# A relational graph layer on one core: narrower column ranges per edge tile, merged products, and four smaller edits

**Profiler page.** The page is one execution under the profiler, slowest core; times in us unless marked ns, Lnnn a source line. Parts: engine busy times, 40 slices in busy tenths (PEclk is TensorE's granted clock), DMA queues, the critical chain, the costliest instruction groups (busy, mean ns, idle before and its releaser), DMA issues.

```text
span 2637.6 us, 42381 instructions
## 1 busy us (share of the span) xinstructions
PE 2339.3 (89%) x13835; PEld 2093.2 (79%) x13835; DVE 1007.2 (38%) x2868; ACT 252.9 (10%) x509; POOL 1683.5 (64%) x1667
## 2 busy tenths in 40 slices
PE   6689989989989898899889988998899989999988
PEld 5578888878878787888778878887888878887877
DVE  4333434333334334333333343333333433343333
ACT  1010101100000000001000100010000100110000
POOL 6766666666666666666666666666666666666660
PEclk8799999989999999999999999998999999998998
DMA  4333333333333233333333233333333333333330
GB/s 137 100 90 92 93 90 87 89 93 92 87 89 95 86 91 91 92 93 87 97 89 91 85 97 88 89 86 93 90 87 92 93 90 92 91 94 89 89 91 12
DMA packets 106949, 237.02 MB, mean 90 GB/s; under 512 B 30580, under 2 KB 54176, under 8 KB 106926
## 3 DMA queue, kind: packets, MB, share of 16 engines
q0 software_dynamic: 79056, 215.91, 28.6%
q1 hardware_dynamic: 27870, 20.81, 2.7%
HBM read 230.13 MB, written 6.62 MB: 90 GB/s over the span
## 4 chain that ended last, share of the span: by engine, by line
PE 81%; issue 10%; another core or an unknown queue 6%; DVE 2%; ACT 1%; DMA 0%; POOL 0%; DVEq 0%; SPq 0%; ACTq 0%; POOLq 0%
PE ps_a L810 59%; PE ps_z L778 21%; ACT a_hi L695 1%; DVE spread L629 1%; PE ps_m L761 0%; DVE a_lo L603 0%; PE ps_f L749 0%; DVE key L556 0%; DVE key_in L561 0%; DVE hits L568 0%; DMA hit_dst<-in_dst,hit_row_i 0%; ACT meta L683 0%; DVE key_hit L565 0%; DVE key_a L552 0%
## 5 line engine op out<-in xcount | busy, mean ns | idle before, releaser
L447 POOL DMA_INDIRECT rows<-in_x,idx x1646 | 1680.6, 1021 | 885.6 <-issue 444.7
L810 PE MATMUL ps_a<-spread,rows 128*128 128x192 f32 (+4 forms) x8820 | 1925.8, 352 | 210.5 <-issue 130.6
L810 PEld LDWEIGHTS ps_a<-spread,rows 128*128 128x128 f32 x8820 | 1442.2, 201 | 337.7 <-issue 163.7
L778 PE MATMUL ps_z<-w_hi,a_hi 128*128 128x256 f32 x1568 | 698.3, 445 | 29.7 <-issue 22.5
L629 DVE TENSOR_SCALAR spread<-col_iota,key,meta 128x256 f32<-128x256 f32 (+4 forms) x1715 | 612.3, 414 | 190.7 <-PE ps_a L810 115.4
L603 DVE TENSOR_TENSOR a_lo<-ps_a,a_hi 128x512 fp32r<-128x512 f32 x392 | 252.5, 686 | 1072.5 <-ACT a_hi L695 764.5
L778 PE MATMUL ps_z<-w_hi,a_lo 128*128 128x256 f32 x1568 | 457.6, 292 | 19.0 <-issue 18.9
L778 PE MATMUL ps_z<-w_lo,a_hi 128*128 128x256 f32 x1568 | 454.8, 290 | 15.7 <-issue 15.3
L695 ACT ACTIVATE a_hi<-ps_a 128x512 fp32r<-128x512 f32 x392 | 212.9, 595 | 1956.9 <-PE ps_a L810 1705.3
L778 PEld LDWEIGHTS ps_z<-w_hi,a_hi 128*128 128x128 f32 x1568 | 312.5, 199 | 80.8 <-issue 34.3
L778 PEld LDWEIGHTS ps_z<-w_lo,a_hi 128*128 128x128 f32 x1568 | 311.9, 199 | 57.4 <-issue 19.2
(11 more groups left out here) (52 smaller groups left out, 143.0 us busy)
## 6 DMA issues: line engine op xcount, KB each, us to landing
rows<-in_x,idx POOLq DMA_INDIRECT x1646
xr<-in_x SPq DMA_DIRECT2D x48, 128.0 KB
out<-z_out SPq DMA_DIRECT2D x48, 128.0 KB
w_raw<-in_L_gnn_weight SPq DMA_DIRECT2D x16, 256.0 KB
raw<-in_src SPq DMA_DIRECT2D x48, 17.5 KB
raw<-in_dst SPq DMA_DIRECT2D x48, 17.5 KB
raw<-in_edge_type SPq DMA_DIRECT2D x48, 17.5 KB
raw<-in_edge_weight SPq DMA_DIRECT2D x48, 17.5 KB
```

The costliest lines, as they stand in the source:

```text
L447: pool.indirect_dma_start(rows[:, rows_slot(b, t), :], None, x, bass.IndirectOffsetOnAxis(ap=idx[:, b[1] % 2, t:t + 1], axis=0), bounds_ch ...
L778: ins = pe.matmul(ps_z[:, (b[1] + 1) % 2, 0:F], a_part[:, (b[1] + 1) % 2, h, r, :], w_part[:, r, h, :], start=n == 0 and m == 0, stop=n == ...
L810: ins = pe.matmul(ps_a[:, g % OPEN, h, (begin - g * GN) * R:(stop - g * GN) * R], rows[:, rows_slot(b, t), h * P:(h + 1) * P], spread[:, s ...
```

**Timings so far.**

- time, median of 3: 2621.37 us (2611.56 to 2621.64)
- profiled execution's own time; its span: 2639.33 us; 2637.6 us
- TensorE matmul / weight load busy: 2339.3 us (89%) / 2093.2 us (79%)
- VectorE, ScalarE, GpSimd busy: 1007.2, 252.9, 1683.5 us (38%, 10%, 64%)
- mean granted clock of TensorE: 0.933
- chain that ended last: PE 81% (sums L810 59%, products L778 21%), issue 10%, unknown queue 6%

**Task.**

```python
def _L0_gnn_ref(h, weight, norm, src, dst, rel_type):
    transformed = jnp.einsum('ni,rio->rno', h, weight)
    msg = transformed[rel_type, src] * norm
    return jax.ops.segment_sum(msg, dst, num_segments=h.shape[0])

x = _layernorm(x + _L0_gnn_ref(x, L0_gnn_weight, edge_weight1, src, dst, edge_type_16), axis=-1)
```

**Change tried.**

`UNIT` goes from 4 to 1: the range of each tile is worked out per destination. The columns of the 35 tiles, 16 a destination, then go

```diff
--- before.py
+++ after.py
@@ -46,7 +46,7 @@
 P = 128
 EPS = 1e-5
 SB = 128
-UNIT = 4
+UNIT = 1
 SPREAD = 3.9
 
 
@@ -90,7 +90,7 @@
     SP = 125
     SC = SROWS // SP
     TAIL = 2 * CE
-    FIRST_AT, TOTAL_AT, HITS_AT = 64, 256, 300
+    FIRST_AT, TOTAL_AT, HITS_AT = 64, 160, 192
     PAD_DST = 1 << 19
 
     assert NB % 2 == 1 and 2 * CT % RING == 0 and 2 * CT % ROWS == 0
@@ -191,6 +191,7 @@
         spread = sb("spread", [P, RING, WMAX])
         xr = sb("xr", [P, F])
         z = sb("z", [P, F])
+        z_own = sb("z_own", [P, F])
         z_stat = sb("z_stat", [P, 6])
         z_mv = sb("z_mv", [P, 2])
         z_std = sb("z_std", [P, 1])
@@ -199,8 +200,7 @@
         flag_f = sb("flag_f", [1, 1])
         flag_i = sb("flag_i", [1, 1], I32)
         w_raw = sb("w_raw", [P, 2, KH, F])
-        w_hi = sbf("w_hi", [P, R, KH, F], F32R)
-        w_lo = sbf("w_lo", [P, R, KH, F], F32R)
+        w_parts = sbf("w_parts", [P, R, KH, 2, F], F32R)
         a_hi = sbf("a_hi", [P, 2, KH, R, SB], F32R)
         a_lo = sbf("a_lo", [P, 2, KH, R, SB], F32R)
         fast.close()
@@ -235,9 +235,11 @@
 
         ps_a = ctx.enter_context(nc.psum_tensor("ps_a", [P, OPEN, KH, GN * R], F32))
         ps_m = ctx.enter_context(nc.psum_tensor("ps_m", [P, 512], F32))
-        ps_f = ctx.enter_context(nc.psum_tensor("ps_f", [P, 512], F32))
+        ps_i = ctx.enter_context(nc.psum_tensor("ps_i", [P, 512], F32))
         ps_z = ctx.enter_context(nc.psum_tensor("ps_z", [P, 2, 512], F32))
 
+        ps_f = ps_m[:, 256:512]
+        iota = ps_i[:, 0:WMAX]
         ps_t = ps_m[:, 0:KH * P].rearrange("p (k e) -> p k e", k=KH)
         ps_d = ps_z[:, 1, 0:P]
         ps_r = ps_a[:, :, 0, :]
@@ -291,6 +293,7 @@
         products_made = sem("products_made")
         own_rows_in = sem("own_rows_in")
         residual_added = sem("residual_added")
+        upper_added = sem("upper_added")
         variance_steps = sem("variance_steps")
         deviation_made = sem("deviation_made")
         rows_normalised = sem("rows_normalised")
@@ -441,12 +444,11 @@
                 pool.memset(win_width[:, t0:t1], float(width)).then_inc(window_widths_made, 1)
 
             gathered = [pool.alloc_register(f"gathered{t}") for t in OPTIONAL]
-            last_row = pool.to_reg(N - 1)
 
             def gather(b, t):
                 pool.indirect_dma_start(rows[:, rows_slot(b, t), :], None, x,
-                                        bass.IndirectOffsetOnAxis(ap=idx[:, b[1] % 2, t:t + 1], axis=0),
-                                        bounds_check=last_row, oob_is_err=False).then_inc(rows_in[t], 16)
+                                        bass.IndirectOffsetOnAxis(ap=idx[:, b[1] % 2, t:t + 1], axis=0)).then_inc(
+                                            rows_in[t], 16)
 
             def confirm():
 
@@ -534,13 +536,6 @@
                 done(dve.tensor_scalar(first_row[0:1, NB - 1:NB], ps_f[0:1, FIRST_AT + NB - 1:FIRST_AT + NB],
                                        float(-(E - TAIL)), 0.0, ALU.add, ALU.max))
                 dve.tensor_copy(first_i[0:1, :], first_row[0:1, :]).then_inc(first_edges_ready, 1)
-
-            def split_edges(b):
-
-                wait(dve, edges_in, b, 64, 64)
-
-                wait(dve, edges_turned, b, 1, 0)
-                dve.tensor_copy(raw_f[:, :, :], raw[:, 0:3, :]).then_inc(edges_converted, 1)
 
             def keys(b):
 
@@ -580,7 +575,9 @@
 
                 wait(dve, products_made, b, 1, -1)
                 wait(dve, own_rows_in, b, 16, -16)
-                dve.tensor_tensor(z[:, :], xr[:, :], ps_z[:, b[1] % 2, 0:F], ALU.add).then_inc(residual_added, 1)
+                dve.tensor_tensor(z_own[:, :], xr[:, :], ps_z[:, b[1] % 2, 0:F], ALU.add).then_inc(upper_added, 1)
+                wait(dve, upper_added, b, 1, -1)
+                dve.tensor_tensor(z[:, :], z_own[:, :], ps_z[:, b[1] % 2, F:2 * F], ALU.add).then_inc(residual_added, 1)
                 wait(dve, residual_added, b, 1, -1)
                 dve.bn_stats(z_stat[:, :], z[:, :]).then_inc(variance_steps, 1)
                 wait(dve, variance_steps, b, 2, -3)
@@ -613,10 +610,8 @@
                             n = WEIGHTS_AT[t]
 
                             dve.wait_ge(w_upper_made, n + 1)
-                            dve.tensor_tensor(w_lo[:, n, :, :], w_raw[:, n % 2, :, :],
-                                              w_hi[:, n, :, :].bitcast(F32), ALU.subtract).then_inc(w_lower_made, 1)
-                        if t == prepare(b)[0]:
-                            next_edges(split_edges, b)
+                            dve.tensor_tensor(w_parts[:, n, :, 1, :], w_raw[:, n % 2, :, :],
+                                              w_parts[:, n, :, 0, :].bitcast(F32), ALU.subtract).then_inc(w_lower_made, 1)
                         if t == prepare(b)[3]:
                             next_edges(keys, b)
                         if t == prepare(b)[5]:
@@ -626,7 +621,7 @@
                         first, end = WIN[t]
 
                         wait(dve, tiles_summed, b, CT, t + 1 - RING)
-                        dve.tensor_scalar(spread[:, slot, 0:(end - first) * R], col_iota[:, 0:(end - first) * R],
+                        dve.tensor_scalar(spread[:, slot, 0:(end - first) * R], iota[:, 0:(end - first) * R],
                                           key[:, b[1] % 2, t:t + 1], meta[:, b[1] % 2, 3, t:t + 1],
                                           ALU.is_equal, ALU.mult).then_inc(spreads_made, 1)
                     for g in range(GROUPS):
@@ -643,12 +638,12 @@
             dve.memset(total[:, :], 0.0).then_inc(window_bases_made, 1)
             dve.memset(ones[:, :], 1.0).then_inc(columns_made, 1)
             dve.memset(eps_col[:, :], EPS).then_inc(columns_made, 1)
-            split_edges((None, 0))
-
             dve.wait_ge(window_bases_made, len(runs([first for first, _ in WIN])) + 1)
             dve.wait_ge(window_widths_made, len(runs([end - first for first, end in WIN])))
             dve.wait_ge(constants_made, 6)
+            dve.tensor_copy(iota, col_iota[:, :]).then_inc(columns_made, 1)
             keys((None, 0))
+            dve.wait_ge(columns_made, 3)
             seek_samples()
             seek = {SEEK_ROW: seek_row, SEEK_EDGE: seek_edge, SEEK_TABLE: seek_table}
             blocks(dve, tile_block)
@@ -674,6 +669,13 @@
             step((b[0], b[1] + 1))
 
         def fast_scalar(act):
+            def convert_edges(b):
+
+                wait(act, edges_in, b, 64, 64)
+
+                wait(act, edges_turned, b, 1, 0)
+                act.activation(raw_f[:, :, :], raw[:, 0:3, :], ACT.Copy).then_inc(edges_converted, 1)
+
             def copy_edges(b):
 
                 k = b[1] % 2
@@ -703,8 +705,10 @@
                             n = WEIGHTS_AT[t]
 
                             act.wait_ge(weights_in[n % 2], 16 * (n // 2 + 1))
-                            act.activation(w_hi[:, n, :, :], w_raw[:, n % 2, :, :], ACT.Copy).then_inc(
+                            act.activation(w_parts[:, n, :, 0, :], w_raw[:, n % 2, :, :], ACT.Copy).then_inc(
                                 w_upper_made, 1)
+                        if t == prepare(b)[0]:
+                            next_edges(convert_edges, b)
                         if t == prepare(b)[2]:
                             next_edges(copy_edges, b)
                     for g in range(GROUPS):
@@ -721,6 +725,7 @@
                         act.activation(z_std[:, :], z_mv[:, 1:2], ACT.Sqrt, bias=eps_col[:, :]).then_inc(
                             deviation_made, 1)
 
+            convert_edges((None, 0))
             copy_edges((None, 0))
             blocks(act, tile_block)
 
@@ -728,6 +733,7 @@
             def seek_count():
 
                 pe.wait_ge(columns_made, 2)
+                pe.wait_ge(edges_copied, 1)
                 pe.wait_ge(samples_compared, SC)
                 for c in range(SC):
                     ins = pe.matmul(ps_f[0:NB, 0:1], below[0:SP, c, :], ones[0:SP, :], start=c == 0,
@@ -755,6 +761,9 @@
                 wait(pe, edges_converted, b, 1, 1)
 
                 wait(pe, edges_copied, b, 1, 0)
+                if b[0] is None and b[1] == 1:
+                    pe.wait_ge(first_edges_ready, 1)
+                wait(pe, optional_hits_ready, b, 1, -1)
                 pe.sem_inc(ticks, 1)
                 for a in range(4):
                     v = raw_f[:, a, :] if a < 3 else raw[:, a, :].bitcast(F32)
@@ -773,11 +782,11 @@
 
                     wait(pe, residual_added, b, 1, -2)
 
-                terms = ((a_hi, w_hi), (a_hi, w_lo), (a_lo, w_hi))
-                for m, (a_part, w_part) in enumerate(terms):
-                    ins = pe.matmul(ps_z[:, (b[1] + 1) % 2, 0:F], a_part[:, (b[1] + 1) % 2, h, r, :],
-                                    w_part[:, r, h, :], start=n == 0 and m == 0,
-                                    stop=n == KH * R - 1 and m == len(terms) - 1)
+                zk, ak = ps_z[:, (b[1] + 1) % 2, :], (b[1] + 1) % 2
```

(4 more changed lines are left out.)

**Estimate beforehand.** TensorE, busy 2339 of 2638 us and 81% of the chain of waits, was taken as the bound: 2621 - 125 (columns) - 20 (products) + 15 (longer waits), about 2490 us, between 2440 and 2550.

**Outcome.** Run time went up by 0.81%.

The kernel after takes 2640.92 us (2628.52 to 2655.88), the kernel before 2621.64 us on the same chip: a ratio of 1.0081 (1.0052 to 1.0111). The change makes it 0.8% slower, where 5% faster was forecast. The two executions that were profiled are no typical ones: that of after, at 2620.94 us, is quicker than all that were timed, and that of before, at 2639.33 us, is slower than all, so the two spans must not be compared with each other.

A forecast was written before the change was run, and what follows sets the result against it.

The forecast's parts named there:

- The columns: TensorE's sum matmuls: narrower ranges cut 8768 columns to 7856 per block and feature half, saving 125 us over 49 blocks.
- waits for spread: TensorE waiting for VectorE's spread, 73 us: claimed to stay, perhaps growing because narrower tiles give a shorter lead.
- The gaps: TensorE's waits for no visible reason, 131 us before the change: claimed to stay.
- 15 us of growth: TensorE's waits, for spread and for no visible reason together, may grow by some 15 us with ten narrower tiles.
- The gathers: GpSimd beside the path: 45 of some 53 us a block, 321 us waiting for TensorE; removing the bounds check alone buys nothing.
- The slower side that the prediction named: GpSimd's gathers without a bound take 1.3 us instead of 1.02, need 55 us a block, end about 2720 us.
- The merge: TensorE's products: same columns, one weight load in three dropped; 1568 triples give 15 to 30 us.
- The conversion: VectorE loses the edge lists' conversion and gains one addition; counted as beside the path, with no saving priced.

**Why the prediction was wrong.**

It forecast 2490 us; 2641 us were measured, with the sign turned. The main cause: the columns of TensorE's matmuls do not set the time of the loop. With half of the sums' columns left out the kernel took 1.010 of the time of before, with all of them 1.008. Time that is taken out of the matmuls comes back as idle time of TensorE, most of it between matmuls that have all they need, and as a lower clock. The prediction took TensorE's columns for the bound and GpSimd's gathers for work beside the path. In the traces the gaps go with the gathers; that the gathers make them is likely, but no run shows it. The sign itself turns on the gathers' bounds check: with it put back alone the kernel took 0.9974 (0.9953 to 0.9995), without it 1.0081 (1.0052 to 1.0111), and on the chip of the former a kernel without it, with the edge lists converted by VectorE, 1.0122 (1.0071 to 1.0173).

**The columns pay where nothing is gathered.** The last of the 49 blocks of sums runs the same code as the others, products too, but GpSimd has no further block to gather for. Three pairs of rows show the stretch from the start of tile 10 to that of tile 34 in the last block but one and then in the last (stretch and its length, busy time of PE, PEld, DVE, ACT, POOL with the number of instructions, granted clock, DMA share, GB/s), first in the kernel before:

```profile
2526.60:2561.00 34.40, 32.88 (x199) 29.02 (x198) 12.64 (x32) 3.13 (x6) 23.70 (x23) 1.00 0.30 87
2582.40:2614.40 32.00, 32.00 (x198) 28.75 (x197) 10.59 (x26) 3.22 (x6) 0.00 (x0) 1.00 0.00 0
```

in the kernel after:

```profile
2514.90:2550.40 35.50, 33.15 (x173) 28.46 (x173) 15.63 (x35) 3.65 (x7) 19.92 (x22) 0.95 0.26 76
2566.90:2597.20 30.30, 30.30 (x175) 27.32 (x174) 12.83 (x26) 3.21 (x6) 0.00 (x0) 1.00 0.00 0
```

and in the kernel after with half of its columns left out:

```profile
2534.20:2569.50 35.30, 30.09 (x174) 26.58 (x173) 14.47 (x31) 3.16 (x7) 20.90 (x23) 0.84 0.28 78
2583.90:2606.60 22.70, 22.70 (x175) 21.69 (x174) 12.83 (x26) 3.21 (x6) 0.00 (x0) 1.00 0.00 0
```

With 22 or 23 gathers in the stretch all three take about 35 us. With none PE is busy all the time at 2.4 GHz, and they take 32.0, 30.3 and 22.7: 1.7 and 7.6 us less from one to the next, where the prediction's price of 1.69 ns a column, but at least 0.195 us a matmul, gives 1.6 and 8.4 (7.6 with the 0.22 us that a matmul of up to 128 columns takes here). In the eleven traces of this study the same stretch of the last block has no gap over 0.2 us and no wait for VectorE's spread; in the loop, with narrow ranges, it takes 33.5 to 39.7 us (means of 44 blocks; single blocks go down to 31.5 with all of the columns). The end of the gathers can be seen in the kernel after. Its last gather, and the last gap of its chain before the loop's end:

```profile
2557.84 0.95 POOL L449 DMA_INDIRECT rows<-in_x,idx  x1 [0.30 <-issue]
```

```profile
2555.99 4.02 issue
2560.01 1.54 PE ps_a L819 x4
```

From 2564 us on that chain is matmuls end to end. The last block also lacks all other transfers and the five to nine VectorE instructions that prepare a next block; moving those instructions to other tiles removed no gaps (the kernel took 1.0421), which leaves the transfers as the likely cause, the gathers among them by far the most (216 of 237 MB, q0 below).

The loop shows the same tie. GpSimd gathers the rows of five tiles in a row and may then have to wait for TensorE. In the loop of the kernel after, gaps of TensorE over 0.2 us without a releaser (with nothing in the trace that TensorE waited for) fill 34% of the time that lies 0.5 to 2 us after the last gather ended on GpSimd (91 of 270 us), 4% of the time before that, with the gathers themselves (73 of 1887 us), and none of the 135 us that lie later; in the kernel before the three shares are 19%, 5% and nothing (the last is at most 3% in the nine other traces). Gathers alone do not make a gap: 92 of the 231 gaps lie in tiles 10 and 26, and none in tiles 12 to 15, where rows are gathered as well. How gathers hold TensorE up was not shown, nor is the order of cause and effect, since GpSimd's pauses mostly wait for TensorE: no kernel without gathers in its loop was tried, nor one that gathers other bytes in as many instructions.

- **The columns** were priced at 125 us, and that price is right as work: TensorE's busy time in the loop, less half of the time at 1.2 GHz, which is lost against 2.4 GHz, fell from 44.4 to 41.9 us a block, 123 us over 49 blocks. The step that failed is the next one, that the engine that is busy 89% of the span and makes 81% of the chain passes its savings on to the end. The narrowing alone, put on the kernel before, measured 1.0048 (1.0001 to 1.0096); taken out of the kernel after, 1.0044 (1.0027 to 1.0060) instead of 1.0081. In both places it bought nothing; with VectorE's preparation of the next block moved to later tiles it bought 0.6% (2728.92 us against 2745.97).
- **Where the saved time went** is in two entries. Over the loop TensorE's idle time rose from 5.0 to 6.8 us a block, and the time at the lower clock from 6.0 to 7.0; with the narrowing alone, on another chip, they are 6.6 and 10.3, with half of the columns 8.9 and 22.8. The clock falls with the gaps and not because matmuls are short: with half of the columns and no gathers it stays at 2.4 GHz (the last row above). The idle time is partly waits for spread (116 us against 73), but those are not the cause: with VectorE's work for the next block moved so that the wait for spread at tile 6 is gone, gaps that wait for nothing visible take its place, and the kernel takes 1.0421 of the time of before. Block by block one stands for the other: over the 44 blocks of the loop of the kernel after their correlation is -0.86. The gaps without a releaser and the waits for spread of blocks 20 to 31 (us; over 0.2 us each) are

```
gaps    2.3  1.9  6.2  1.3  3.8  1.1  6.5  2.3  4.5  6.8  5.4  5.3
spread  2.3  6.5  0.0  6.2  1.6  6.5  1.0  5.2  0.5  0.0  0.0  1.5
```

- **The gaps** had been seen (131 us for no visible reason) and were kept as a constant, with 15 us of growth for gaps and waits together. They were the sign that something other than the matmuls sets TensorE's pace. A share of busy time near 90% with a remainder that nothing explains is not yet a bound.
- **The gathers** were said to buy nothing when they get shorter, since GpSimd waits 321 us for TensorE and so lies beside the path. That slack was real (it grew to 413 us), but the shorter gathers go with a slower kernel: with the bound back they take 1002 ns instead of 948, and the kernel is 1.1% faster, some 28 us. The slower side that the prediction named, longer gathers, is the wrong way round. By what path the bound's removal costs is open: with it back the gaps without a releaser are no fewer (4.1 us a block against 3.7), and the time at 1.2 GHz is longer (8.4 against 7.0).
- **The merge** was priced at 15 to 30 us, from the boundary between matmuls. Putting the three products back cost 2.0% (1.0287 against 1.0081), some 54 us. The sign was right and the size short: what it saves is not work at full clock (41.4 us a block with three products; 41.5 on the same chip with two and the column numbers read from SBUF) but idle time (7.9 against 7.1) and time at the lower clock (10.6 against 9.5). It has a third fewer product instructions on TensorE.
- **The column numbers in PSUM** were given no price. VectorE's spreads of 256 columns follow one another after 452 ns where it was 322 (0.52 ns a column from SBUF, 1.04 from PSUM, from the start-to-start times of the widths from 128 to 256). The Trainium skill, VectorE: DVE Perf Modes, "Why PSUM operands drop a tier", says that float32 from PSUM runs without the doubled mode that SBUF allows. This trace agrees, to the factor of two. It is 3.5 us a block of VectorE's busy time (1024.6 us in the loop against 869.5), and reading SBUF again measured 1.0043 (1.0026 to 1.0061), some 0.4% under the kernel after, with intervals that overlap.
- **The conversion**: back on VectorE 1.0122 (1.0071 to 1.0173), no gain.

The parts that were undone do not add up to the whole. The merge is worth 2.0%, the bound's removal costs 1.1%, the narrowing and PSUM some 0.4% each, if that much, as these two ran on another chip than the kernel after: that would still be a small gain, and 0.8% of loss was measured. Some 30 us are not assigned; the shared PSUM bank with its further waits was not tried alone.

A rival for the gaps is code loading. The queues on the page of the kernel after (packets, MB, share of the engines' time):

```profile
q0 software_dynamic: 79056, 215.91, 28.9%
q1 hardware_dynamic: 27870, 20.81, 2.7%
q8 instruction: 11, 0.18, 0.0%
q14 instruction: 11, 0.08, 0.0%
```

The instructions' packets lie in the first 290 us and after 2600, so none in the loop from its second pass on, and the gaps are not put down to them. The Trainium skill, Runtime: NRT & Kernel Launch, "Instruction fetch mechanics", says that engines stream instructions in blocks of 16 KiB and that a taken branch out of the buffer costs a fetch. The eleven packets of q8 have that size (0.18 MB), and the trace shows no such fetch where the gaps are.

**What to carry to other kernels.**

Before a saving is priced on the busiest engine, halve its work in a kernel that leaves part of the sum out, and look in the trace for a place where the same code runs without the other engines' traffic, such as the last pass of a loop: here either would have shown that the columns set the time only where nothing is gathered. An engine that waits for the busiest one, and so has slack, is not by that beside the path: here its shorter gathers went with a kernel that is 1.1% slower. Gaps with no releaser in the middle of ready work are to be explained before a saving is priced: here the time that was taken out of the work came back as gaps, as waits and as a lower clock.

**What the runs showed of the hardware that was not expected.**

- In blocks with gathers, ready matmuls of 0.2 us on TensorE start 0.7 us apart for some microseconds at a time; in the same stretch of the program without gathers there are no such gaps (30.3 us against 35.5, and with half of the columns 22.7 against 35.3).
- TensorE's granted clock spent 22.8 of 52.6 us a block at 1.2 GHz with half of the columns, 7.0 of 52.1 with all of them, at the same number of matmuls and nearly the same time.
- TensorE's signals come late at times: the semaphore that tells that the edge lists are turned is updated up to 7.35 us after the recorded end of the last of those matmuls in the loop of the kernel after, 4.2 us in the mean. Of its 41 updates that are over 1 us late 37 come 1.2 to 2.5 us after the last gather ended on GpSimd, where 9% of the time lies.
- A gather of 128 rows by indirect DMA takes GpSimd 947 to 955 ns without a bounds check (eight kernels) and 1002 to 1021 ns with it (three).
- A float32 matmul of the sums has a floor: in the kernel with half of the columns those of 32, 64 and 128 columns all start 0.22 us after one another (medians, no gap between); in the kernel after those of 192 columns start 0.32 us after one another. The 0.195 us that the prediction read off a block's last tile, two matmuls of 64 columns, is a little short.
